# Routing and dispatch of a mixture of experts: in two halves of the tokens, into fixed rooms of 2048 rows

**Profiler page.** The page is one execution under the profiler, slowest core; times in us unless marked ns, Lnnn a source line. Parts: engine busy times, 40 slices in busy tenths (PEclk is TensorE's granted clock), DMA queues, the critical chain, the costliest instruction groups (busy, mean ns, idle before and its releaser), DMA issues. The chain is left out here.

```text
span 910.6 us, 14463 instructions
## 1 busy us (share of the span) xinstructions
PE 693.9 (76%) x4255; PEld 518.0 (57%) x4255; DVE 594.5 (65%) x1590; ACT 399.4 (44%) x990; POOL 294.2 (32%) x303
## 2 busy tenths in 40 slices
PE   4999868734889389139986998989976787759991
PEld 2999835633767267138866574656544544436660
DVE  4797478548598511386667657889847666546675
ACT  3201334525735133254443536767756333327660
POOL 1373144530000256201000002545410566665552
PEclk9999868866799789659996889999997689879996
DMA  9993001220100121327009421222100122212515
GB/s 281 229 222 165 1 21 51 70 68 0 47 0 1 13 33 23 107 113 321 1 1 184 117 70 35 77 76 76 52 25 18 45 65 57 66 52 59 167 53 142
DMA packets 79563, 72.97 MB, mean 80 GB/s; under 512 B 9617, under 2 KB 73884, under 8 KB 78976
## 3 DMA queue, kind: packets, MB, share of 16 engines
q1 hardware_dynamic: 68000, 57.56, 24.4%
q0 software_dynamic: 7072, 12.40, 5.0%
q10 hardware_dynamic: 4416, 2.10, 0.9%
HBM read 42.85 MB, written 27.46 MB: 77 GB/s over the span
## 5 line engine op out<-in xcount | busy, mean ns | idle before, releaser
L3502 POOL DMA_INDIRECT ys<-work,back_to x78 | 79.4, 1018 | 83.7 <-DVE work L3461 42.9
L3345 PE MATMUL banks<-weights,work 128*128 x156 | 92.3, 678 | 7.7 <-issue 6.5
L2544 DVE TENSOR_REDUCE work<-banks 128x2 f32<-128x512 f32 x128 | 83.3, 682 | 15.9 <-PE banks L2535 15.0
L3358 PEld LDWEIGHTS banks<-consts,work 128*128 128x128 f32 x156 | 22.0, 155 | 76.3 <-issue 52.8
L3368 PE MATMUL banks<-weights,work 128*128 x312 | 55.4, 305 | 4.8 <-DVE work L3461 3.6
L816 POOL DMA_INDIRECT xs<-t,idx x48 | 50.3, 1048 | 25.3 <-DMA ys<-work,back_to 11.9
L1206 POOL DMA_INDIRECT g<-rows,back_to x16 | 15.4, 960 | 127.2 <-DVE back_to L1931 116.1
L3358 PE MATMUL banks<-consts,work 128*128 128x128 f32 x156 | 34.5, 307 | 28.4 <-DVE work L3450 12.0
L2535 PE MATMUL banks<-work 96*128 96x256 bf16 x256 | 49.5, 278 | 8.7 <-DVE work L2544 6.2
L3368 PEld LDWEIGHTS banks<-weights,work 128*128 128x128 f32 x312 | 46.7, 215 | 7.2 <-issue 6.5
L2948 PE MATMUL banks<-work 99*128 99x256 bf16 x256 | 48.5, 274 | 1.5 <-issue 1.2
(11 more groups left out here) (508 smaller groups left out, 1933.3 us busy)
## 6 DMA issues: line engine op xcount, KB each, us to landing
weights<-in_w SPq DMA_DIRECT2D x1, 6668.0 KB, 19.5
weights<-in_w SPq DMA_DIRECT2D x1, 4569.5 KB, 34.7
work<-xs SPq DMA_DIRECT2D x62, 64.5 KB
weights<-in_r SPq DMA_DIRECT2D x1, 2950.5 KB, 26.1
xs<-zero SPq DMA_DIRECT2D x1, 2600.0 KB, 29.6
xs<-zero SPq DMA_DIRECT2D x1, 2580.0 KB, 35.8
work<-xs SPq DMA_DIRECT2D x39, 65.0 KB
weights<-in_w SPq DMA_DIRECT2D x1, 2124.5 KB, 12.1
```

The lines of the kernel that those rows point to most:

```text
L2544: v.tensor_reduce(self.mxb[:, 2 * h:2 * h + 2], self.n.bank(bank).rearrange("p (r n) -> p r n", r=2), AX, ALU.max, negate=True).then_inc(* ...
L3345: pe.matmul(self.mid(t), self.hT[t % 4], w1[:, bass.ds(off * 4, 512)], start=True, stop=True).then_inc(*self.prod1.up())
L3358: ins = pe.transpose(self.mid(m)[:, 128 * f:128 * f + 128], self.ha[m % 4][:, 128 * f:128 * f + 128], self.c["ident"])
L3502: g.indirect_dma_start(ys[:, :], bass.IndirectOffsetOnAxis(ap=n.back_to[:, t:t + 1], axis=0), self.yb[t % self.RETURNS], None, bounds_chec ...
```

**Starting point.**

| | us |
|---|---|
| time, median of 3 runs | 923.56 (923.14 to 931.13) |
| the profiled execution's own time | 911.9 |
| its span in the trace | 910.6 |
| PE (TensorE) busy | 693.9 (76%) |
| DVE (VectorE) busy | 594.5 (65%) |
| ACT (ScalarE) busy | 399.4 (44%) |
| POOL (GpSimd) busy | 294.2 (32%) |
| softmax of the last layer, about | 553 to 681 |
| opening of the two mixtures, about | 681 to 716 |
| loop over expert tiles, about | 716 to 894 |

**Reference program.**

```python
normed  = layernorm(x, ln1_g, ln1_b)
blended = ls1 * ((1 - alpha) * ssm(normed) + alpha * gated_attention(normed))
flat    = layernorm(x + blended, ln2_g, ln2_b)              # tokens of "the mixture"
topp, topi = top_k(softmax(flat @ Wg), 2);  topp /= topp.sum(-1) + 1e-8
moe_out = sum_e topp[e] * ((silu(flat @ W1[e]) * (flat @ W3[e])) @ W2[e])
s = x * sum(weights) + ... + ls2 * moe_out                  # the branch s

t  = x_in * rsqrt(mean(x_in**2) + eps) * norm_scale         # tokens of "the FFN"
top_v, top_i = top_k(t @ gate_w + gate_b, 2);  w = softmax(top_v)
g  = silu(x_in + sum_e w[e] * (swiglu(t @ mlp1[e] + b1[e]) @ mlp2[e] + b2[e]))
out = x_in + s * g
```

**Modification.** Each expert of the mixture gets a room of 2048 rows in `xs[2]` (135 tiles long now), so a row's place needs only the count of the tokens before it, not the totals. The tokens are taken in two groups of 8 tiles. Group 0 is normalised, routed, placed and dispatched from inside the softmax's steps (from step 92 on DVE, 112 to 124 on ACT and PE, then GpSimd); group 1 in `Opening`. The reciprocal root is taken by three Newton steps on DVE. SyncE reads each mixture tile's first row from `row_of`. GpSimd sends all dispatches first and then scatters every tile's answers. In the expert loop, PE and DVE read their weight offset at the head of a step. The clearing of `xs[2]` (135 tiles of 128 rows) goes behind the weight loads at the start. The cut diff:

```diff
-        tiles = (24, 1, 40, 40)
+        tiles = (24, 1, 135, 40)
...
-        for i, tiles in enumerate((24, 32, 40, 40)):
-            sp.dma_start((n.ys if i == 1 else n.xs)[i].rearrange("(t p) c -> p t c", p=P),
-                         grow(n.zero[:, 0:C + (1, 0, 2, 1)[i]], tiles)).then_inc(*n.cleared[i].up())
+        clear = lambda i, tiles: sp.dma_start((n.ys if i == 1 else n.xs)[i].rearrange("(t p) c -> p t c", p=P),
+                                              grow(n.zero[:, 0:C + (1, 0, 2, 1)[i]], tiles)).then_inc(*n.cleared[i].up())
+        clear(0, 24)
+        clear(1, 32)
+        clear(3, 40)
...
+        clear(2, 135)
...
+            if s == 114:
+                self.mix.pe_turn(0, 0, [h.mx.at(127)])
+            if s == 117:
+                self.mix.pe_turn(0, 1, [self.mix.copied.at(0)])
+            if s == 119:
+                self.mix.pe_logits(0)
+            if s == 124:
+                self.mix.pe_prefix(0)
...
+        factors, choose, gates, place = mix.dve_factors(0), mix.dve_choose(0), mix.dve_gates(0), mix.dve_place_group(0)
...
-            m = s - 48
-            if m >= 0 and m % 8 == 4 and m < 80:
-                self.blend.early(m // 8)
+            if s == 16:
+                self.mix.dve_first()
+            if s >= 41 and (s - 41) % 16 in (0, 2) and s < 128:
+                self.blend.early((s - 41) // 16 * 2 + (s - 41) % 16 // 2)
+            if s in (132, 134):
+                self.blend.early((s - 108) // 2)
+            if s >= 92:
+                take(factors, 1 if s < 108 else 2)
+            if s >= 120:
+                take(choose, 5)
+            if s >= 124:
+                take(gates, 2)
+            if s >= 126:
+                take(place, 3)
...
+            if s == 112:
+                self.mix.act_rows(0)
+            if s in (115, 118):
+                self.mix.act_turned(0, (s - 115) // 3)
+            if s == 123:
+                self.mix.act_exps(0)
...
-        yield
+        yield from self.mix.pool_group(0)
...
+class MixRoute(Router):
+    GROUPS, ROOM, PACE = ((0, 8), (8, 16)), 2048, 4
...
+    def pe_turn(self, g, r, free):
+        n, pe, bank = self.n, self.tensor, (1, r)[g]
+        for s in free:
+            pe.wait_ge(*s)
+        for k in range(4):
+            t = 8 * g + 4 * r + k
+            pe.wait_ge(*self.row(t))
+            ins = pe.transpose(n.bank(bank)[:, k * 128:(k + 1) * 128], n.t1[:, t, :], self.c["ident"])
+        ins.then_inc(*self.turned.up())
...
+    def act_rows(self, g):
+        n, a = self.n, self.scalar
+        a.wait_ge(*self.factors.at(g))
+        for t in range(*self.GROUPS[g]):
+            if t % 3 == 2:
+                a.activation(n.t1[:, t, :], n.s[:, t, :], ACT.Identity, bias=n.v[5][:, t:t + 1],
+                             scale=n.v[4][:, t:t + 1]).then_inc(*self.rows_a.up())
+
+    def act_turned(self, g, r):
+        n, a, first = self.n, self.scalar, 8 * g + 4 * r
+        a.wait_ge(*self.turned.at(2 * g + r))
+        a.activation(n.g[:, first:first + 4, :], n.bank((1, r)[g]).rearrange("p (t c) -> p t c", c=C), ACT.Identity,
+                     bias=n.w3["ln2_b"], scale=n.w3["ln2_g"]).then_inc(*self.copied.up())
...
+    def pe_logits(self, g):
+        for r in range(2):
+            pe.wait_ge(*self.copied.at(2 * g + (r if g else 1)))
+            for k in range(4 * r, 4 * r + 4):
+                ins = pe.matmul(n.bank(1 - g)[:, k * E:(k + 1) * E], n.g[:, 8 * g + k, :], w, start=True, stop=True)
+        ins.then_inc(*self.lg_mm.up())
...
+    def pe_prefix(self, g):
+
+        pe, ps, marks = self.tensor, self.n.bank(1, 9 * E).rearrange("p (t e) -> p t e", e=E), self.marks[g]
+        pe.wait_ge(*self.asked.at(g))
+        pe.matmul(ps, self.c["before"], marks, start=True, stop=False)
+        for k in range(8):
+            ins = pe.matmul(ps[:, k + 1:9, :], self.c["ones"], grow(marks[:, k, :], 8 - k), start=False, stop=(k == 7))
+        ins.then_inc(*self.summed.up())
...
+    def dve_factors(self, g):
+
+        n, v, D, T = self.n, self.vector, self.D, self.group(g)
+        st = n.stats[:, T, :]
+        diff, both, q, var, y, nmr, t = (n.v[i][:, T] for i in (0, 1, 2, 3, 4, 5, 10))
+        v.wait_ge(*D.now())
+        v.tensor_tensor(diff, st[:, :, 1], st[:, :, 4], ALU.subtract).then_inc(*D.up())
...
+        for k in range(3):
+            v.wait_ge(*D.now())
+            v.tensor_tensor(t, y, y, ALU.mult).then_inc(*D.up())
...
+        v.wait_ge(*self.factors.at(g))
+        for t in range(*self.GROUPS[g]):
+            if t % 3 != 2:
+                v.tensor_scalar(n.t1[:, t, :], n.s[:, t, :], n.v[4][:, t:t + 1], n.v[5][:, t:t + 1], ALU.mult,
+                                ALU.add).then_inc(*self.rows_d.up())
...
+    def dve_choose(self, g):
+
+        n, v, D, T = self.n, self.vector, self.D, self.group(g)
+        lg, first, second, u, l2 = (n.k8[i][:, T, :] for i in (0, 1, 2, 3, 4))
+        top, next_, low, p2 = (n.v[i][:, T] for i in (6, 7, 8, 1))
+        io = grow(self.c["iota8"], 8)
+        v.wait_ge(*self.lg_mm.at(g))
+        v.tensor_copy(lg, n.bank(1 - g, 8 * E).rearrange("p (t e) -> p t e", e=E)).then_inc(*self.lg.up())
+        v.wait_ge(*self.lg.at(g))
+        for cur, m, oh in ((lg, top, first), (l2, next_, second)):
+            v.tensor_reduce(m, cur, AX, ALU.max).then_inc(*D.up())
...
+        v.tensor_tensor(self.marks[g][:, 0:8, :], first, second, ALU.add).then_inc(*self.asked.up())
...
+    def dve_place_group(self, g):
...
+        v.tensor_tensor(at, ps[:, 0:8, :], grow(self.bases[g], 8), ALU.add).then_inc(*D.up())
+        v.tensor_tensor(self.bases[g + 1], ps[:, 8, :], self.bases[g], ALU.add).then_inc(*D.up())
+        yield
+        for i in range(2):
+            v.wait_ge(*D.now())
+            v.tensor_tensor(u, n.k8[1 + i][:, T, :], at, ALU.mult).then_inc(*D.up())
+            v.wait_ge(*D.now())
+            v.tensor_reduce(out, u, AX, ALU.add).then_inc(*D.up())
+            v.wait_ge(*D.now())
+            v.tensor_copy(idx[:, i, T], out).then_inc(*self.placed.up())
...
+    def dve_tiles(self):
...
+        v.tensor_scalar(past, rounded, -1.0, float(self.ROOM), ALU.mult, ALU.add).then_inc(*D.up())
...
+        v.tensor_tensor(tf, tf, past[0:1, :].unsqueeze(1).broadcast_to((1, TILES, E)), ALU.mult).then_inc(*D.up())
+        v.wait_ge(*D.now())
+        v.tensor_reduce(n.tile_n[:, :], tf, AX, ALU.add).then_inc(*D.up())
+        v.wait_ge(*D.now())
+        v.tensor_tensor(n.row_of[:, :], n.tile_n[:, :], self.c["tile_start"][0:1, :], ALU.add).then_inc(*self.tiles.up())
...
+    def pool_group(self, g):
+
+        n, p, T = self.n, self.gpsimd, self.group(g)
+        idx, gates, ids = n.routes[0][0], n.routes[0][1], n.t1_ids[:, T, C]
+        if g == 0:
+            p.wait_ge(*n.cleared[2].at(0))
+        p.wait_ge(*self.gated.at(2 * g + 1))
+        p.wait_ge(*self.placed.at(2 * g + 1))
+        for j in range(2):
+            if j:
+                p.wait_ge(*self.sent.at(16 * g + 7))
+            p.tensor_copy(n.t1_ids[:, T, C + 1], gates[:, j, T])
+            if j:
+                p.tensor_scalar(ids, ids, float(TOK), None, ALU.add).then_inc(*self.G.up())
+            else:
+                p.tensor_copy(ids, self.c["row_id"][:, T]).then_inc(*self.G.up())
+            p.wait_ge(*self.G.now())
+            for k, t in enumerate(range(*self.GROUPS[g])):
+                if k % self.PACE == 0 and k:
+                    p.wait_ge(*self.sent.at(16 * g + 8 * j + k - 1))
+                p.indirect_dma_start(n.xs[2][:, :], bass.IndirectOffsetOnAxis(ap=idx[:, j, t:t + 1], axis=0),
+                                     n.t1_ids[:, t, :], None).then_inc(*self.sent.up())
+                yield
...
-                    sp.wait_ge(*self.sent.done())
-                xs, r = (n.xs[3], t) if self.ffn(t) else (n.xs[2], t - self.FFN)
+                    sp.wait_ge(*self.mix.sent_done())
+                    sp.wait_ge(*self.mix.tiles.at(1))
                 if t >= 8:
                     sp.wait_ge(*self.turned.at(t - 8))
                     sp.wait_ge(*self.told(t - 8))
-                sp.dma_start(self.rows[t % 8][:, 0:xs.shape[1]], xs[r * P:(r + 1) * P, :]).then_inc(*self.row_in[t % 8].up())
+                if self.ffn(t):
+                    src = n.xs[3][t * P:(t + 1) * P, :]
+                else:
+                    k = t - self.FFN
+                    src = n.xs[2][bass.ds(sp.value_load(n.row_of[0:1, k:k + 1], min_val=0, max_val=134 * P), P), :]
+                sp.dma_start(self.rows[t % 8][:, 0:src.shape[1]], src).then_inc(*self.row_in[t % 8].up())
...
+    def pe_load(self, t):
+
+        pe = self.tensor
+        if t >= self.TILES or t in self.pe_off:
             return
         if t == 0:
             pe.wait_ge(*self.route.tiles.at(0))
         if t == self.FFN:
             pe.wait_ge(*self.mix.tiles.at(0))
-        self.pe_off[t] = off = self.offset(pe, t)
-        w1 = n.w3["mlp1" if self.ffn(t) else "w13"]
```

(262 more changed lines are left out.)

22 lines of the change are left out of this document (9 added, 13 removed).

**Predicted.** The prediction took DVE's chain to bound the opening, and PE and DVE waiting for each other the FFN tiles. Opening and softmax net 2 us, cadence 9: 923.6 - 2 - 9 = 912 us, range 898 to 926.

**Effect.** The edit saved 1.5% of the run time.

The changed kernel took 906.12 us (median; 901.74 to 906.42) against 923.35 us of the kernel before; ratio 0.985, 95% interval 0.980 to 0.990. The ratio is estimated from executions in the faster of the chip's two states alone and is not the quotient of the two medians. The executions of before spread widely (911.9 to 931.1 us) and the profiled one is the shortest, so the two traces differ by less, 910.6 against 905.1 us of span. Beside the experiments the kernel before was timed again, 19 times for each group of three: medians 913.11 and 915.57 us. The change as made was not timed there, so the experiments are compared by their ratios.

The account below looks back on a forecast made before the run.

Parts of the forecast that it names:

- The opening gets 6 us shorter: Opening, between attention and expert loop: DVE carries the chain; routing only half the tokens there shortens it by 6 us.
- The softmax pays 4 us: Last quarter of the softmax: about 12 us of DVE and 5 us of PE work enter, PE waits, costing 4 us.
- Moving the dispatches is worth little, since GpSimd lags without holding anyone: FFN tiles: the 32 dispatches at 1.0 us each hold nobody, 28 answer buffers stand between; moving them gains little.
- The FFN tiles' cadence improves by 9 us through the weight-offset loads: FFN tiles, 2.8 us each: offset loads at the step's head save 0.3 us a tile, 9 us over 31 tiles.
- The mixture's tiles and the end stay: Mixture's expert tiles and the kernel's end, after the FFN tiles: claimed to stay as they are, no change in time.
- The longer clearing lies in a free stretch: Clearing of `xs[2]` behind the weight loads at the start: claimed to meet no other transfers; no cost put in the sum.

**Why the prediction was right in its time and wrong in its reason.**

The main cause of the gain is that half of the mixture's tokens are routed beside the attention: the opening has only the other half to route, and 16 of the 32 dispatches leave before the first expert answer. With that half alone put back behind the attention, rooms and all else kept, the kernel took 922.89 us, a ratio to the kernel before of 1.0065, against 0.985 for the change as made. In the traces the softmax was 8 us shorter with it put back, the opening 18 and the FFN tiles 9 us longer.

Below, the FFN tiles are the 30 between the ninth FFN answer and the last, and a row is a run of GpSimd's indirect DMAs (dispatches and scatters) with 0.3 us between one and the next.

- *The opening gets 6 us shorter.* Right: from the attention's last copy to the first expert answer 28.7 us became 22.7. With both halves in it, it took 40.5.
- *The softmax pays 4 us.* The direction held, the term was mis-sized: 105.7 us became 116.9, 11 more. The forecast put the cost on PE's waits, but PE's idle time grew by only 2 us, although DVE was nearly full (22.94 of 24 us) and PE once stood 1.79 us for it; its busy time grew by 9, from 94.9 to 104.3 us of a stage that it had nearly filled. A part of that is the clock, which the forecast left out: the granted clock averaged 0.77 for 22 us in which PE was busy 20.41, and three products that took 0.66 us there took 0.43 later. The Trainium skill, "TensorE: Matmul & The Clock Gate", section "What's actually happening", has activity release a throttle; the trace agrees in that the granted clock was back at 1.00 from 684 us, after PE had been busy without a break since 676. The clock is the smaller part: with the weight-offset loads put back, the softmax ran at a mean granted clock of 0.99 and still took 114.8 us. What brought the clock down is not shown; the kernel before had a pause of 2.40 us on PE at the same place and kept the full clock.
- *Moving the dispatches is worth little, since GpSimd lags without holding anyone.* This step failed. Taking the dispatches as a burden on buffers, it was right: before and after the change, each answer buffer had been scattered over 40 us before its next answer came. But in long rows DVE itself stands. With the kernel before changed to issue all 32 dispatches ahead of the scatters, in rows of up to 27, the FFN tiles took 93.1 us; with nearly every row held to four besides, they took 75.4. In the kernel before, 24 dispatches stood among the FFN tiles; in the change as made one does: 91.5 us became 75.4. That DVE's waits make up all of these 16 us is not shown; its idle time without a named releaser fell by 9 us, its waits for PE's products by another 9, while its waits for ACT and for its own results grew.
- *The FFN tiles' cadence improves by 9 us through the weight-offset loads.* This step failed too, and it carried the sum. With the loads put back the kernel still took 904.23 us (ratio 0.9875); with the loads alone moved in the kernel before, 915.99 us (ratio 1.004). The idle time called "issue" ahead of DVE's bias sum, 5.6 us in 44, was read as the load; hoisting the load did not shorten the FFN tiles (93.5 us, before 91.5). Among tiles without stalls the loads' place was worth about 0.1 us a tile (2.2 against 2.1 on the mean), not 0.3.
- *The mixture's tiles and the end stay.* The end did (19.7 and 19.9 us); the mixture's tiles became 4 us longer (66.2 to 70.4). With the offset loads put back beside their users they took 67.5; with the loads hoisted alone in the kernel before, 65.1. Why they grew was not tried.
- *The longer clearing lies in a free stretch.* The transfers now run to about 109 us instead of 79, and the first layer's first dispatch came at 122.6 us, before at 125.1: no cost is seen.

That the total fell into the range was in part luck, as errors met: 16 us instead of 9 from the FFN tiles, 11 instead of 4 lost in the softmax, and 4 in the mixture's tiles and 3 ahead of the attention's first copy where none was forecast. Of the forecast's gain of 11.6 us the two traces show 5.5; the medians show 17.2.

What stays open: which resource DVE waits for in such a row, whether the issuing or the transfers in flight count (every break waited for the four before it to land), and what makes the kernel before spread over 19 us from one execution to the next. Limiting the rows of scatters in the changed kernel cut the time from its first to its last FFN answer from 97.6 to 91.4 us in the trace, but not the kernel's time (906.67 us).

**What to carry to other kernels.**

Idle time that the profile calls "issue" or "remote" is not explained by the instruction that stands next to it; move that instruction alone before building a forecast on it. Look instead at what another engine does during each such gap: here, in the expert tiles, every gap of DVE over 4 us without a named cause stood in or just behind an unbroken row of GpSimd's indirect DMAs, and breaking the rows shortened the tiles. Such a row need not hold DVE up (one of 16 in the first layer did not), so break the row before counting on it. Work moved beside an almost full stage is paid nearly in full: PE was busy 94.9 of the softmax's 105.7 us, the moved half brought its busy time to 104.3, and the softmax grew by 11 us.

**What the runs showed of the hardware.**

Among the expert tiles of the last layer, DVE waited over 4 us for nothing that the profile names only in or just behind unbroken rows of eight or more indirect DMAs, mostly 1.28 us from start to start. Longest such wait among the FFN tiles, with a releaser "remote" or "issue", by the row it stands in: 3.54 and 4.12 us in rows of 8, 4.62 in 13, 5.90 and 7.94 in rows of 14, 4.66 in 15, 6.15 in 16, 12.08 in 19, 12.82 in 27; rows of six gave up to 3.21, and in the rows of four none was over 2 us (a mixture tile waited 3.32 us in one). In the two that were followed on PE (5.90 and 12.82 us), the product that DVE takes over had started 7.6 and 10.0 us before DVE did. It was not the fetching of instructions, at least not in the longest: between 732 and 776 us of that run no packet passed on the instruction queues.

The length of a row alone does not do it. In the first layer of the kernel before, 16 dispatches in an unbroken row (125.06 to 147.68 us) left DVE busy 19.49 of 22.62 us, and its longest wait, 1.65 us, was for ACT. Window of the kernel before (us, then busy and count of PE, PEld, DVE, ACT, POOL, granted clock, DMA share, GB/s), and the timeline of POOL and DVE at its end:

```profile
125.06:147.68 22.62, 19.67 (x64) 9.95 (x64) 19.49 (x47) 10.29 (x17) 18.05 (x16) 0.86 0.14 45
...
145.39 1.02 POOL L816 DMA_INDIRECT xs<-t,idx  x1 [0.30 <-issue]
146.11 0.69 DVE L1492 TENSOR_TENSOR work<-work,consts 128x512 f32<-128x512 f32 x1
146.71 0.97 POOL L816 DMA_INDIRECT xs<-t,idx  x1 [0.30 <-issue]
146.71 0.68 DVE L1496 TENSOR_TENSOR work<-banks,consts 128x512 f32<-128x512 f32 x1
```

What makes the difference was not tried.

The Trainium skill, "SBUF — State Buffer", section "SBUF: two separate sides", names a port pair that GpSimd and some of DVE's operations share under an exclusive lock, held for a whole instruction. One such instruction here takes 0.98 us with 0.30 us to the next, and DVE stood through up to ten of them; whether that lock is the cause no run here shows.
